# One normalisation block on VectorE, issued in two steps instead of one

## The chip, the cores and the metric

The kernel runs on one core of one Trainium2 chip. The metric is the device time of one execution in microseconds (us). Lower is better.

## What is computed

The input is eight sequences of 256 tokens with 128 features. They are layer-normalised, and the sum of three things is returned: the tokens, a windowed attention block, and a layer of routed experts with a shared expert. The attention is unusual, and it is where the change lies:

```
corr = dot(g, g) / (norm * norm + 1e-8), masked to a window of 128, then (corr + 1) / 2
denom = mean(corr over keys) + 0.5
fitness = 1 / (denom * sum over queries of 1 / denom)
attn = softmax(corr * fitness, masked)        # per head, 16 heads of width 8
out = (attn @ v) @ Wo.T + bo
experts: swiglu of 32 experts, top 4 per token, and a shared swiglu
```

The kernel does not build the softmax as such. It forms three sums per query and head: the plain sum of v in the window, the sum of corr times v, and the sum of corr squared times v. With a weight called alpha it combines them as (second * 2 * alpha + first) * alpha + plain, and it divides the result by the same combination of a column of ones.

## The kernel before

**Tiling.** The 2048 tokens are 16 tiles of 128. A chunk is four tiles, which is two sequences (`SEQS = 2`), so there are four chunks. After a long head, which normalises, projects and routes all the tokens, a loop runs over the chunks: three turns of a hardware loop and one written out behind it (`last_turn`). The feed-forward work of a chunk is 17 pairs of experts (`PAIRS`), and the attention work is 32 pairs of a sequence's head (`CHUNK_HEADS`).

**The order.** One turn is 16 slots long. A table `first_time` gives each kind of step a time in slots and a count; step k of a kind lies 16 / count slots after step k - 1 (0.93 of that for the expert steps). The table is sorted, and each engine walks the sorted list and issues only the kinds that it knows. The times of different engines are skewed against each other, and count only within an engine. Every engine works strictly in its order; the data dependences are semaphore waits.

**VectorE around the change.** The block of the change, `weigh`, comes once for each sequence, so twice a turn and eight times in all. For k = 0 the steps stand in this order: `denominator0`, `glu10`, `low8`, `weigh0`, `correlate22`, `correlate23`, `glu11`, `low9`, `correlate24`, `correlate25`, `glu12`. For k = 1: `denominator1`, `glu1`, `weigh1`, `correlate6`, `correlate7`, `glu2`, `low0`, the last six of them but `weigh1` being for the next chunk. In `last_turn` there is no next chunk, so nothing of it stands behind `weigh1`. Neither kind occurs in the head.

- `weigh` (lines 1005 to 1046) has a reciprocal of a PSUM bank (L1007), then alpha (L1011), the three instructions L1024, L1027 and L1030 that build the numerator in `num` and `num2`, then L1034, which adds `plain`, the reciprocal L1037, and L1040, which writes `attended` (a view of the buffer `outcome`). Each waits for the one before it (`own(j)`).
- `correlate` (L969) multiplies scores in PSUM by a damping tile, into `corr`. It needs the scores of TensorE and the window of GpSimd.
- `glu` (L990) multiplies silu(up1) by up3. It releases the gate of GpSimd (L601), and a TensorE bank.
- `low` (L960) makes the low part of a hidden tile.

**TensorE around the change.** For k = 0: `fit0` (L1235, L1236), `up1` of pair 11, `mix_corr4` and `mix_square4` (L1205), `score11` (L1182, L1184), `up3` of pair 11 (L1265 to L1267), `down7` (L1279 to L1281), `attend0` (L1242), `up1` of pair 12, `score12`, `add_attended0` (L1248), `up3` of pair 12, `down8`, `up1` of pair 13, `mix_corr5` and `mix_square5`. For k = 1: `up3` of pair 2, `attend1`, `up1` of pair 3, `score4`, `add_attended1`, `up3` of pair 3, `up1` of pair 4. `attend` transposes `attended` and waits for L1040:

```
if kind == "attend":
    pe.wait_ge(attended_ready.sem, attended_ready.after(c, k))
```

**ScalarE around the change.** For k = 0: `damp25`, `square22` (L747), `attend_keep0` (L762), `high10` (L738), `silu12` (L759), `damp26`. For k = 1: `damp9`, `square6`, `attend_keep1`, `y_keep0`, `high1`, `silu3`. `square22` needs `correlate22`; `attend_keep0` copies the result of `attend0`, and `add_attended0` waits for it.

**GpSimd around the change.** For k = 0: the gate of pair 10 (L601), the window of head 24 (L590, L592), the gate of pair 11, the windows of heads 25 and 26, the gate of pair 12. For k = 1, the window of head 9 falls beside the block.

**DMA.** All transfers are issued by the SP queue. None belongs to the steps that are changed.

Of the kernel before, what the change touches and what calls it, by code (L numbers as in the profile page):

```python
# [8 lines left out]
def windowed_attention_and_routed_experts(nc, tokens_in, project_in, bias_in, out_bias_in, attn_out_in,  # L9
# [17 lines left out]
    HEADS, HD = 16, 8  # L27
    SEQ_TILES = 2
# [7 lines left out]
    SEQS = CHUNK_TILES // SEQ_TILES  # L36
# [17 lines left out]
    with ctx:  # L54
# [117 lines left out]
        def flat(buf):  # L172
# [73 lines left out]
            "low": (5.54, PAIRS),  # L246
            "denominator": (12.31, SEQS),
            "weigh": (12.76, SEQS),
            "add_keep": (14.60, SEQS),
            "finish_keep": (23.77, 1),  # L250

# [522 lines left out]
        def _(dve):  # L774
# [165 lines left out]
            def run(turn, todo):  # L940
                for i, (kind, k, ahead) in enumerate(todo):
# [21 lines left out]
                    if kind == "correlate":  # L963

                        g, h = k // QUAD, k % QUAD
# [28 lines left out]
                    def own(j):  # L994

                        dve.wait_ge(norm_step.sem, norm_step.after(c, first + j))

                    if kind == "denominator":

                        dve.wait_ge(sums_kept.sem, sums_kept.after(c, 2 * k + 1))  # L1000
                        nc.vector.tensor_scalar(mean_d[:, :, :], sums[k][:, 0, :, :, HD], 1.0 / (4 * SEQ), 1.0,
                                                ALU.mult, ALU.add).then_inc(norm_step.sem, 1)
                        own(0)
                        nc.vector.reciprocal(inv[:, :, :], mean_d[:, :, :]).then_inc(fitted.sem, 1)
                    if kind == "weigh":
                        dve.wait_ge(tb_written["fit"].sem, tb_written["fit"].after(c, k))
                        nc.vector.reciprocal(total[:, :], TB[:, 0:HEADS]).then_inc(tb_read["fit"].sem, 1)  # L1007
                        dve.wait_ge(tb_read["fit"].sem, tb_read["fit"].after(c, k))
                        dve.wait_ge(fitted.sem, fitted.after(c, k))

                        nc.vector.scalar_tensor_tensor(  # L1011
                            out=alpha[:, :, :], in0=inv[:, :, :], scalar=0.25,
                            in1=total[:, :].unsqueeze(1).to_broadcast([P, SEQ_TILES, HEADS]),
                            op0=ALU.mult, op1=ALU.mult).then_inc(norm_step.sem, 1)
                        own(1)
                        M = SEQ_TILES * HEADS
                        a_b = alpha[:, :, :].rearrange("p t h -> p (t h)").unsqueeze(2).to_broadcast([P, M, HD + 1])

                        def rows(buf):
                            return buf.rearrange("p t h w -> p (t h) w")  # L1020

                        first_sum, second_sum = rows(sums[k][:, 0]), rows(sums[k][:, 1])

                        nc.vector.scalar_tensor_tensor(out=rows(num[:, :, :, :]), in0=second_sum, scalar=2.0, in1=a_b,  # L1024
                                                       op0=ALU.mult, op1=ALU.mult).then_inc(norm_step.sem, 1)
                        own(2)
                        nc.vector.tensor_tensor(rows(num2[:, :, :, :]), rows(num[:, :, :, :]), first_sum,  # L1027
                                                ALU.add).then_inc(norm_step.sem, 1)
                        own(3)
                        nc.vector.tensor_tensor(rows(num[:, :, :, :]), rows(num2[:, :, :, :]), a_b,  # L1030
                                                ALU.mult).then_inc(norm_step.sem, 1)
                        own(4)
                        dve.wait_ge(tb_read["plain"].sem, tb_read["plain"].after(c, k))
                        nc.vector.tensor_tensor(rows(num2[:, :, :, :]), rows(num[:, :, :, :]), rows(plain[k][:, :, :, :]),  # L1034
                                                ALU.add).then_inc(norm_step.sem, 1)
                        own(5)
                        nc.vector.reciprocal(inv_sum[:, :, :], num2[:, :, :, HD]).then_inc(norm_step.sem, 1)  # L1037
                        own(6)
                        dve.wait_ge(tb_written["attend"].sem, tb_written["attend"].after(c, k - 1))
                        nc.vector.tensor_tensor(  # L1040
                            attended[:, :, :].rearrange("p t (h w) -> p (t h) w", w=HD),
                            rows(num2[:, :, :, 0:HD]),
                            inv_sum[:, :, :].rearrange("p t h -> p (t h)").unsqueeze(2).to_broadcast([P, M, HD]),
                            ALU.mult).then_inc(attended_ready.sem, 1)
                        dve.wait_ge(attended_ready.sem, attended_ready.after(c, k))
                        dve.sem_inc(norm_step.sem, 1)
# [6 lines left out]
                    if kind == "finish_keep":  # L1053
# [6 lines left out]
                        dve.sem_inc(tb_read["finish"].sem, 1)  # L1060

            run(-1, head)
            dve.wait_ge(piece_low, len(pieces))
            with dve.Fori(0, CHUNKS - 1) as turn:
                run(turn, steps)
            run(CHUNKS - 1, last_turn)

        @block.tensor
# [268 lines left out]
```

## Time and profile before

| | us |
|---|---|
| median of 3 runs | 337.32 |
| lowest and highest | 337.03, 338.38 |
| the profiled execution | 337.57 |
| its span, from its first to its last instruction | 335.1 |

| engine | busy us | share of the span |
|---|---|---|
| TensorE (PE) | 279.6 | 83% |
| VectorE (DVE) | 280.8 | 84% |
| ScalarE (ACT) | 256.5 | 77% |
| GpSimd (POOL) | 229.2 | 68% |

The busy shares are means over the span. The first 80 us or so are the head, in which TensorE mostly waits; then come the turns. Times in the trace are counted from the first instruction of the span.

### The profile page before, as it was taken

To read this page: it belongs to the slowest core of one execution; us is meant where nothing else is said; L and a number is where in the kernel's file an instruction comes from. 1 tells how busy PE (TensorE), PEld (TensorE's weight loads), DVE (VectorE), ACT (ScalarE), POOL (GpSimd) and SP (SyncE) were. 2 spreads that over 40 slices of the span, in tenths; PEclk is the share of its full clock that TensorE was granted. 3 is DMA by queue.
4 is the path that set the end of the run, shared out by engine and by line. 5 is a ranking of instruction groups with operands and counts; after the bars stand their busy time and mean duration, and the time that the engine had idled before them with its cause. 6 is when DMAs were issued, how large, how long until landed. Compare 5 with 4: busy or idle time off the path is not lost.

```text
span 335.1 us, 8510 instructions
## 1 busy us (share of the span) xinstructions
PE 279.6 (83%) x2207; PEld 200.4 (60%) x2207; DVE 280.8 (84%) x524; ACT 256.5 (77%) x596; POOL 229.2 (68%) x383
## 2 busy tenths in 40 slices
PE   0476013987999999899999998999999999999973
PEld 0465001655676768576767675777677767767742
DVE  4888989488979898988879888979798889898982
ACT  1486807997897899698978987989679888977821
POOL 8204973268886896598758965987599579776810
PEclk9998555699999999999999999999999999999995
DMA  6901830479446666845673565477755646746100
GB/s 208 358 1 53 210 116 1 83 205 221 122 170 226 195 163 176 159 95 166 212 188 115 166 154 128 127 169 199 184 104 189 161 121 112 196 130 129 32 0 31
DMA packets 30727, 48.40 MB, mean 144 GB/s; under 512 B 3952, under 2 KB 11632, under 8 KB 30704
## 3 DMA queue, kind: packets, MB, share of 16 engines
q1 hardware_dynamic: 30704, 48.14, 53.2%
q8 instruction: 9, 0.15, 0.2%
q14 instruction: 14, 0.11, 0.1%
HBM read 44.58 MB, written 3.54 MB: 144 GB/s over the span
## 4 chain that ended last, share of the span: by engine, by line
PE 64%; DVE 24%; ACT 4%; issue 3%; DMA 3%; DVEq 0%; POOL 0%; ACTq 0%; SPq 0%; POOLq 0%
PE H L1265 10%; PE U L1205 10%; PE H L1267 8%; PE H L1266 8%; PE S L1182 5%; PE Y L1279 5%; PE Y L1280 4%; PE Y L1281 4%; PE TA L1218 2%; DMA planes_dram<-planes 2%; PE TB L1248 2%; DVE num L1030 2%; DVE alpha L1011 1%; DVE num L1027 1%; DVE num L1024 1%
## 5 line engine op out<-in xcount | busy, mean ns | idle before, releaser
L601 POOL TENSOR_TENSOR xT<-xT,up_stage 128x512 f32<-128x512 f32 x64 | 90.7, 1417 | 27.1 <-DVE xT L990 19.9
L590 POOL TENSOR_SCALAR_AFFINE_SELECT damp<-damp 128x256 f32<-128x256 f32 x128 | 64.2, 501 | 41.5 <-ACT damp L713 41.4
L969 DVE SCALAR_TENSOR_TENSOR corr<-damp,S 128x384 f32<-128x384 f32 x128 | 67.0, 548 | 11.7 <-POOL damp L592 6.5
L747 ACT ACTIVATE corr<-corr 128x384 f32<-128x384 f32 x128 | 65.7, 515 | 14.1 <-DVE corr L969 14.1
L711 ACT ACTIVATE damp<-row_log,key_log 128x256 f32<-128x256 f32 x128 | 64.2, 502 | 12.6 <-POOL key_log L576 11.7
L960 DVE TENSOR_TENSOR hidden_lo<-xT,hidden_hi 128x512 fp32r<-128x512 f32 x68 | 66.4, 976 | 1.0 <-ACT hidden_hi L738 0.9
L1265 PE MATMUL H<-x_hi,up_hi 128*128 (+1 forms) x136 | 62.1, 457 | 1.2 <-ACT xT L759 1.0
L990 DVE TENSOR_TENSOR xT<-xT,H 128x512 f32<-128x512 f32 x68 | 46.4, 682 | 12.4 <-PE H L1267 6.6
L1266 PE MATMUL H<-x_lo,up_hi 128*128 (+1 forms) x136 | 54.0, 397 | 0.0
L1267 PE MATMUL H<-x_hi,up_lo 128*128 (+1 forms) x136 | 53.9, 396 | 0.0
L713 ACT ACTIVATE damp<-row_log,key_log 128x128 f32<-128x128 f32 x128 | 50.3, 393 | 0.0
L738 ACT ACTIVATE hidden_hi<-xT 128x512 fp32r<-128x512 f32 x68 | 42.4, 624 | 9.8 <-PE Y L1281 8.6
L1205 PE MATMUL U<-corr,v 128*32 128x256 f32 (+1 forms) x1024 | 48.2, 329 | 0.0
L759 ACT ACTIVATE xT<-H 128x512 f32<-128x512 f32 x68 | 40.1, 589 | 10.1 <-PE H L1267 8.5
L592 POOL TENSOR_SCALAR_AFFINE_SELECT damp<-damp 128x128 f32<-128x128 f32 x128 | 45.1, 353 | 0.0
L1205 PEld LDWEIGHTS U<-corr,v 128*32 128x32 f32 x1024 | 28.7, 109 | 21.4 <-issue 9.5
L1265 PEld LDWEIGHTS H<-x_hi,up_hi 128*128 128x128 f32 x136 | 25.8, 189 | 10.4 <-issue 3.2
L1267 PEld LDWEIGHTS H<-x_hi,up_lo 128*128 128x128 f32 x136 | 25.8, 190 | 6.1
L1279 PE MATMUL Y<-hidden_hi,down_hi 128*128 128x512 f32 x68 | 28.3, 417 | 0.0
L1182 PE MATMUL S<-key_query 32*128 32x256 f32 x128 | 27.7, 390 | 0.7 <-DVE corr L969 0.7
L1266 PEld LDWEIGHTS H<-x_lo,up_hi 128*128 128x128 f32 x136 | 26.0, 191 | 2.4
L1280 PE MATMUL Y<-hidden_lo,down_hi 128*128 128x512 f32 x68 | 26.9, 396 | 0.0
(182 smaller groups left out, 421.6 us busy)
## 6 DMA issues: line engine op xcount, KB each, us to landing
row_log<-logs_dram SPq DMA_DIRECT2D x32, 512.0 KB, 5.6
up_stage<-gates_dram SPq DMA_DIRECT2D x128, 128.0 KB, 4.6
key_query<-planes_dram SPq DMA_DIRECT2D x48, 128.0 KB, 3.3
planes_dram<-planes SPq DMA_DIRECT2D x4, 512.0 KB, 6.2
up_stage<-up_in SPq DMA_DIRECT2D x2, 640.0 KB, 7.9
x<-tokens_in SPq DMA_DIRECT2D x4, 256.0 KB, 4.1
tokens_out<-x SPq DMA_DIRECT2D x4, 256.0 KB, 2.2
corr<-up_in SPq DMA_DIRECT2D x1, 768.0 KB, 6.9
```

Of the source, the lines that this page charges most:

```text
L590: nc.gpsimd.affine_select(out=t[:, 0:3:2, :], in_=t[:, 0:3:2, :], compare_op=ALU.is_ge, fill=outside, base=0, pattern=[[0, 2], [1, P]], ch ...
L601: nc.gpsimd.tensor_tensor(hidden[hidden_slot[k]], hidden[hidden_slot[k]], gate_row[slot][:, :], ALU.mult).then_inc(gated_done.sem, 1)
L711: nc.scalar.activation(damp[k % T_RING][:, 0:2, :], rows[:, :, h, :], ACT.Tanh, bias=key_log[s][:, 0, at:at + 1])
L713: nc.scalar.activation(damp[k % T_RING][:, 2, :], rows[:, 1, h, :], ACT.Tanh, bias=key_log[s][:, 1, at:at + 1]).then_inc(damped.sem, 1)
L747: nc.scalar.activation(corr2[g % 2][:, h, :], corr[g % 2][:, h, :], ACT.Square, scale=0.5).then_inc(squared2.sem, 1)
L960: nc.vector.tensor_tensor(hidden_lo[slot][:, :], hidden[slot][:, :], hidden_hi[slot][:, :].bitcast(f32), ALU.subtract).then_inc(low_done.s ...
L969: nc.vector.scalar_tensor_tensor(out=corr[g % 2][:, h, :], in0=damp[k % T_RING][:, :, :].rearrange("p a b -> p (a b)"), scalar=1.0, in1=S[ ...
L990: nc.vector.tensor_tensor(hidden[hidden_slot[k]], silu, H3[:, :], ALU.mult).then_inc(glu_done.sem, 1)
L1205: last = nc.tensor.matmul(U[h * COL_TILE:(h + 1) * COL_TILE, cols], pair, rhs, start=(power == 0 and t == 0 and side == 0), stop=(t == 1 a ...
L1265: nc.tensor.matmul(bank[:, :], up_hi[:, k, which, :], xs_hi, start=True, stop=False)
L1266: nc.tensor.matmul(bank[:, :], up_hi[:, k, which, :], xs_lo, start=False, stop=False)
L1267: nc.tensor.matmul(bank[:, :], up_lo[:, k, which, :], xs_hi, start=False, stop=True).then_inc(done.sem, 1)
```

## The change

`weigh` keeps its first five instructions, and the last three (L1034, L1037, L1040), with the waits that stand among them, become a step of their own, `settle`. It gets the time 13.30, which is 0.54 of a slot after `weigh`. In VectorE's order for k = 0 this puts `correlate22`, `correlate23` and `glu11` between `weigh0` and `settle0`. For k = 1 it puts `correlate6` and `correlate7` there (`settle1` comes at 5.30 of the next turn's count and `glu2` at 5.32). In `last_turn`, nothing comes between `weigh1` and `settle1`. No instruction is added or removed, and the other engines' orders are as before.

```
             "weigh": (12.76, SEQS),
+            "settle": (13.30, SEQS),
             "add_keep": (14.60, SEQS),
...
                         own(3)
                         nc.vector.tensor_tensor(rows(num[:, :, :, :]), rows(num2[:, :, :, :]), a_b,
                                                 ALU.mult).then_inc(norm_step.sem, 1)
+                    if kind == "settle":
                         own(4)
                         dve.wait_ge(tb_read["plain"].sem, tb_read["plain"].after(c, k))
                         nc.vector.tensor_tensor(rows(num2[:, :, :, :]), rows(num[:, :, :, :]), rows(plain[k][:, :, :, :]),
```

The helper `rows` and the number `M` move out of the branch, since both steps use them.

## Rows read from the trace of the kernel before

**Rows 1.** The page, busy time, share of the span and instructions of each engine.

```profile
PE 279.6 (83%) x2207; PEld 200.4 (60%) x2207; DVE 280.8 (84%) x524; ACT 256.5 (77%) x596; POOL 229.2 (68%) x383
```

**Rows 2.** Busy time by engine in one turn; then clock, DMA share, GB/s.

```profile
161.00:226.00 65.00, 63.57 (x526) 45.56 (x525) 56.74 (x98) 55.40 (x136) 50.37 (x88) 1.00 0.58 157
```

**Rows 3.** Waits of TensorE's matmuls, 84 to 333 us: total, times, longest.

```profile
PE TB L1242 <- DVE outcome L1040: 6.7, 7, 2.6
PE TB L1287 <- DVE x L1051: 0.6, 1, 0.6
```

**Rows 4.** Timeline of VectorE at k = 0 of chunk 1: start, duration.

```profile
168.72 1.42 DVE L1030 TENSOR_TENSOR num<-num,alpha 128x288 f32<-128x288 f32 x1
170.17 0.54 DVE L1034 TENSOR_TENSOR num<-num,plain 128x288 f32<-128x288 f32 x1
...
171.22 0.43 DVE L1040 TENSOR_TENSOR outcome<-num,inv_sum 128x256 f32<-128x256 f32 x1
172.04 1.02 DVE L969 SCALAR_TENSOR_TENSOR corr<-damp,S 128x384 f32<-128x384 f32 x2 [0.39 <-DVE outcome L1040]
172.98 0.68 DVE L990 TENSOR_TENSOR xT<-xT,H 128x512 f32<-128x512 f32 x1
173.57 0.69 DVE L960 TENSOR_TENSOR hidden_lo<-xT,hidden_hi 128x512 fp32r<-128x512 f32 x1
...
176.06 0.56 DVE L969 SCALAR_TENSOR_TENSOR corr<-damp,S 128x384 f32<-128x384 f32 x1 [1.33 <-POOL damp L592]
```

**Rows 5.** Timeline of TensorE at the same place.

```profile
170.82 0.39 PE L1281 MATMUL Y<-hidden_hi,down_lo 128*128 128x512 f32 x1
171.71 0.44 PE L1242 MATMUL TB<-ident,outcome 128*128 128x128 f32 x2 [0.49 <-DVE outcome L1040]
...
172.77 0.72 PE L1182 MATMUL S<-key_query 32*128 32x256 f32 x2
173.12 0.44 PE L1184 MATMUL S<-key_query 32*128 32x128 f32 x2
173.57 0.68 PE L1248 MATMUL TB<-wo,outcome 128*128 128x128 f32 x4
```

**Rows 6.** Timeline of GpSimd at the same place.

```profile
168.45 1.37 POOL L601 TENSOR_TENSOR xT<-xT,up_stage 128x512 f32<-128x512 f32 x1 [0.59 <-DMA up_stage<-gates_dram]
...
173.74 1.68 POOL L601 TENSOR_TENSOR xT<-xT,up_stage 128x512 f32<-128x512 f32 x1 [2.88 <-DVE xT L990]
```

**Rows 7.** VectorE, all eight instances: duration in ns, least, median, most.

```profile
L1030 DVE TENSOR_TENSOR num<-num,alpha x8: 457/458/1449, 104.8 to 325.9; 128x288 f32<-128x288 f32 x8
...
L1040 DVE TENSOR_TENSOR outcome<-num,inv_sum x8: 424/426/426, 106.2 to 327.3; 128x256 f32<-128x256 f32 x8
```

**Rows 8.** Timeline of ScalarE at k = 0 of chunk 1.

```profile
172.63 0.53 ACT L747 ACTIVATE corr<-corr 128x384 f32<-128x384 f32 x1 [2.38 <-DVE corr L969]
173.06 0.36 ACT L762 ACTIVATE outcome<-TB 128x256 f32<-128x256 f32 x1
```

**Rows 9.** Timeline of TensorE at k = 0 of chunk 0.

```profile
106.71 0.39 PE L1281 MATMUL Y<-hidden_hi,down_lo 128*128 128x512 f32 x1
106.94 0.38 PE L1242 MATMUL TB<-ident,outcome 128*128 128x128 f32 x2
```

**Rows 10.** Timeline of GpSimd at k = 0 of chunk 0.

```profile
106.83 1.28 POOL L601 TENSOR_TENSOR xT<-xT,up_stage 128x512 f32<-128x512 f32 x1 [2.92 <-DMA up_stage<-gates_dram]
```

**Rows 11.** Timeline of VectorE at k = 1 of chunk 0.

```profile
138.87 1.02 DVE L969 SCALAR_TENSOR_TENSOR corr<-damp,S 128x384 f32<-128x384 f32 x2 [0.39 <-POOL damp L592]
139.81 0.68 DVE L990 TENSOR_TENSOR xT<-xT,H 128x512 f32<-128x512 f32 x1
```

**Rows 12.** Timeline of TensorE at the same place.

```profile
138.54 0.44 PE L1242 MATMUL TB<-ident,outcome 128*128 128x128 f32 x2 [0.90 <-DVE outcome L1040]
...
141.39 0.40 PE L1267 MATMUL H<-x_hi,up_lo 128*128 x1
141.80 0.51 PE L1265 MATMUL H<-x_hi,up_hi 128*128 x1
```

More of the change, by code:

```diff
@@ L248, in windowed_attention_and_routed_experts @@
             "weigh": (12.76, SEQS),
+            "settle": (13.30, SEQS),
             "add_keep": (14.60, SEQS),
@@ L1004, in run, with rows @@
                         nc.vector.reciprocal(inv[:, :, :], mean_d[:, :, :]).then_inc(fitted.sem, 1)
+                    M = SEQ_TILES * HEADS
+                    def rows(buf):
+                        return buf.rearrange("p t h w -> p (t h) w")
                     if kind == "weigh":
@@ L1015, in run @@
                         own(1)
-                        M = SEQ_TILES * HEADS
                         a_b = alpha[:, :, :].rearrange("p t h -> p (t h)").unsqueeze(2).to_broadcast([P, M, HD + 1])
-                        def rows(buf):
-                            return buf.rearrange("p t h w -> p (t h) w")
                         first_sum, second_sum = rows(sums[k][:, 0]), rows(sums[k][:, 1])
@@ L1031, in run @@
                                                 ALU.mult).then_inc(norm_step.sem, 1)
+                    if kind == "settle":
                         own(4)
```

## The prediction

> **What bounds the kernel now.** I read the page first, for the shares of busy time. TensorE and VectorE are level there, at 83% and 84% of the span [rows 1], which says nothing of which one sets the end. So I cut out one turn with the view by stretches: in 65.0 us TensorE is busy 63.57 us, 98%, and VectorE 56.74 us, 87% [rows 2]. In the turns TensorE is the bound, with the full clock granted (1.00 in the same row, which is the 2.4 GHz level), so a microsecond that it loses there is lost from the end. Next the view of waits, to see where it does lose one. Over all four turns the largest entry of its matmuls is L1242, which is `attend`: 6.7 us in 7 waits, for L1040, the last instruction of the block that is changed; the next largest is 0.6 us [rows 3]. So the reader is to see that the only place at which TensorE waits to speak of is behind this block, and that it waits for the block's last instruction, not for its first. Last, the timelines of the engines around one block, to see what stands beside it.
>
> At k = 0 of chunk 1 L1040 runs from 171.22 to 171.65, and `attend0` starts at 171.71 [rows 4, 5]. TensorE's matmul before it began at 170.82, and the spacing in such a run of matmuls is 0.23 us (106.71 to 106.94 where nothing is waited for [rows 9]), so it could have gone on at 171.05. At k = 1 the wait is longer, 0.90 us in the row [rows 12].
>
> **The change part by part.** No instruction, wait or transfer is added or removed, so VectorE's own total stays. No DMA is moved, and the queues of SP and GpSimd keep their order. What moves is L1034, L1037 and L1040, behind two correlates and (at k = 0) a `glu`. TensorE's order is unchanged, so `attend` still stands ahead of `up1` of the next pair, the scores, `add_attended` and all that follows; everything there is queued behind L1040.
>
> *Step 1, k = 0: L1040 comes later by what is put before it.* The two correlates take 0.94 us (172.04 to the start of the next instruction at 172.98) and the `glu` 0.59 us (to 173.57) [rows 4], 1.53 us in all. Would they have to wait for their inputs? In the timeline of before the scores, `up3` and silu that they need are done by 170.5 us, and their windows by 167.9, while they would start at 170.17. So they run at once, but for the first of the eight blocks (below).
>
> *Step 2, k = 0: a wait for GpSimd that the block didn't have here.* `glu11` releases GpSimd's gate of pair 11. Before, it started 0.08 us after the `glu` ended (173.66 to 173.74), and its 1.68 us held 0.4 us of waiting for L960, which ran beside it [rows 4, 6]. Now the `glu` ends at about 171.8, L1034 starts at 171.70 and ends at 172.16, and the gate runs behind it for some 1.28 us (its duration undisturbed [rows 10]), to 173.4. L1040, due at 172.6, falls right into it. What that costs is not shown for L1040, which took 424 to 426 ns all eight times; but it is shown for L1030 of the same kind (two operands in SBUF), 457 ns at least and 1449 at most [rows 7]: at 168.72 it took 1.42 us, while a gate ran from 168.45 to 169.82, and ended 0.32 us behind it [rows 4, 6]. Bounds: nothing (the rows of L1040), or 0.65 us (L1040 ends 0.3 us behind the gate, at 173.7, and not at 173.05). I take 0.65, since L1030 is the nearer case: there a gate was running, and beside L1040 none was.
> The Trainium skill (SBUF — State Buffer, the section SBUF: two separate sides) has the pair of ports that VectorE and GpSimd share as an exclusive lock, which a VectorE instruction with two SBUF inputs needs and waits for until the other's instruction is over. By that rule the 0.65 us is due at every k = 0, as in the sum below; by the row of L1040 alone it would be nothing, and the sum 3 us less. The trace's 1.42 us for L1030 agrees with the rule.
> So L1040 ends at 173.7 and not 171.65, and `attend0` comes 2.0 us later (1.4 without the gate).
>
> *Step 3, k = 0: what TensorE gets back.* Before, two things behind `attend` were late too, because the correlates stood behind the block. The scores' second matmuls came 0.35 us after the first (172.77, 173.12), and `add_attended` another 0.45 us on (173.57) [rows 5]; it waited for L762, which ran 173.06 to 173.42, and that stood behind L747, which had waited 2.38 us for a correlate [rows 8]. Undisturbed, these two spacings are 0.22 and 0.15 us, as at the other scores in TensorE's timeline. With the correlates done early, up to 0.43 us is given back. L762 now starts right after `attend`, 0.5 us behind its start, and is done at +0.9 us, while `add_attended` is due at +1.45, so it no longer waits. I take 0.41. ScalarE stands idle ahead of L762 in place of L747; `high10` and `silu12` come later by about 1.3 us, less than TensorE itself, so nothing is waiting for them. Net per block: 2.0 - 0.4 = 1.6 us with the gate, 1.0 us without. VectorE itself is some 0.6 us late at `low9`, which is covered by the 1.33 us that it waited a little later for a window [rows 4]: that window stands behind the same gate, and comes earlier now.
>
> There are three such blocks (chunks 1 to 3): 3 x 1.6 = 4.8 us (3.0 without).
>
> *Step 4, the first block (k = 0 of chunk 0).* TensorE did not wait here (106.71 to 106.94 is the bare spacing [rows 9]), so every delay counts from 106.94. `glu11` now has to wait for `up3` of pair 11, over at 106.4, so it runs 106.45 to 107.05. A gate that waited for its transfer runs 106.83 to 108.11 [rows 10], so L1034 would end at 108.4 and L1040 at 109.3: `attend0` at 109.35, 2.4 us late, 2.2 net of a smaller gain at `add_attended`. Without the gate L1040 ends at 108.4 and the net is 1.3. If the next gate too comes between L1037 and L1040, it is 1.1 more. I take 2.2.
>
> *Step 5, k = 1 (chunks 0 to 2; in `last_turn` nothing comes between).* Only the two correlates are put before L1040: 0.94 us [rows 11]. The windows that they need were done by 134.3 us, long before. The gain at the scores and `add_attended` is the same 0.41, and a third wait gets shorter: `up1` of pair 4 started 0.41 us after the matmul before it and not 0.23 (141.39, 141.80 [rows 12]), held by a silu behind `y_keep`; that silu is now hardly later than before, so 0.17 more comes back. Net 0.94 - 0.41 - 0.17 = 0.36 us. A window of GpSimd (0.41 and 0.54 us) runs at 137.7 to 138.6 beside L1034; at most 0.3 us can be lost to it. I take 0.1: 0.45 us each, 3 x 0.45 = 1.35.
>
> *Does a later attend cost what it is later?* Between two blocks TensorE shows next to no wait, so it has no gap to catch up in. VectorE and ScalarE might have: but at the start of each block VectorE hangs on TensorE (a `glu` that waits for L1267 at k = 1; at k = 0 a copy that waited for L1205 at 160.29, and no gap since). A turn that is later on TensorE makes them later too. So the losses add up.
>
> **The sum.** 4.8 + 2.2 + 1.35 = 8.35 us on the profiled execution's 337.57, which is 345.9. That execution lies 0.25 us above the median of the runs, 337.32, so 345.7 us against that median. Of the 337.57 us, 335.1 are the span, and the 2.5 around it don't change.
>
> **The rivals.**
> *The gates don't hit L1040.* If a gate's transfer lands late, or the gate slips in before L1034, step 2 falls away: 3 x 1.0 + 1.3 + 3 x 0.36 = 5.4 us, 342.7. For it: before, gates waited for transfers (0.59 and 2.92 us in the rows [rows 6, 10]). Against: pair 11's rows were issued some 1.3 us behind pair 10's, which landed at 168.4, and the gate is now due at 171.9.
> *More knock-on.* Nothing of step 3 comes back, the second gate of step 4 hits, and the whole 0.94 us is lost at k = 1: 3 x 2.03 + 3.4 + 3 x 0.94 = 12.3 us, 349.6. It takes a ScalarE or GpSimd instruction that becomes late behind the idle time ahead of L762.
> *It is hidden anyway.* The correlates and the `glu` are 1.5 to 2 us earlier; if VectorE, ScalarE and GpSimd use that to arrive at the next block earlier against TensorE, each wait shrinks again until the turn is as before: 337 to 339 us. Against it is that the start of each block hangs on TensorE.
> *Faster.* The long idle of ScalarE behind the block (2.38 us [rows 8]) and of GpSimd (2.88 us [rows 6]) goes, since the correlates and the `glu` come first. If TensorE were really held by what these two deliver and `attend` could be late for free, the gains of step 3 and 5 alone would be left: 7 x 0.41 + 3 x 0.17 = 3.4 us, 333.9. It decides from the point at which `attend` is no longer the first thing that TensorE waits for; the row of 6.7 us in 7 waits against 0.6 for the next [rows 3] speaks against it.
>
> **How the numbers follow.** The forecast has a chance of 0.50, the gates missing L1040 0.25, more knock-on 0.06, hidden 0.12, faster 0.07. 0.5% of the time is 1.7 us, about what a measurement of this kernel can tell from no change. The first three are slower by more than that, and a small part of the fourth: slower 0.84. Same 0.10, faster 0.06. The range runs from 341.3, a little under the case without the gates (its 342.7 less what the recovered spacings might add), to 348.6, short of the worst sum; it leaves out the last two cases and most of the knock-on one.
>
> **What would show it right or wrong.** Right: TensorE's waits at L1242 grow from 6.7 to some 14 to 17 us and no other wait of it grows; the two correlates stand directly behind L1030; L1040 at k = 0 takes about 1 us and not 0.43, and ends just behind a gate; ScalarE's long wait moves from L747 to L762; a turn gets about 2 us longer than 65.0; the last turn's k = 1 is unchanged. Wrong: L1040 stays at 0.43 us (step 2), the scores and `add_attended` still show 0.35 and 0.45 us (step 3), or VectorE stops waiting for TensorE ahead of the block, so that `attend` comes earlier in the turn (the losses don't add up).

## The result and the profile after

The changed kernel takes 352.82 us (median of 4 runs, 351.06 to 354.48) against 337.85 for the kernel before beside it (337.03 to 339.57). The ratio is 1.0436, with a 95% interval of 1.0365 to 1.0506: 15 us slower. Slower was forecast, but as 345.7 us with 348.6 as the upper end, so the size was wrong by nearly a factor of two. Medians here and below are of all runs; a ratio and its interval leave out the slow runs of both kernels, those more than 1.5% above the fastest of the same kernel. The profiled executions differ by 13.5 us (337.57 and 351.06), and their spans by 14.0 (335.1 and 349.1); the trace is read against that.

In the changed kernel the lines have moved: `attend` is L1245, the block's last instruction (L1040 before) is L1043, the scores are L1185 and L1187, `add_attended` is L1251, and the up matmuls are L1268 to L1270. First the busy time in one turn, as in [rows 2], here from `fit0` of chunk 1 to that of chunk 2.

```profile
171.10:239.40 68.30, 64.11 (x526) 46.46 (x526) 57.78 (x98) 55.72 (x136) 50.87 (x87) 0.98 0.61 148
```

The turn is 68.3 us long and not 65.0. TensorE's busy time rose too, by 0.5 us for the same 526 matmuls, and its clock is 0.98 and not 1.00. Then TensorE's longest waits, as in [rows 3].

```profile
PE TB L1245 <- DVE outcome L1043: 17.0, 8, 2.6
PE TB L1290 <- DVE x L1054: 0.6, 1, 0.6
```

Its wait for the block grew from 6.7 to 17.0 us, and no other wait of its matmuls grew. That is 10.3 us of the 14.0. The timeline of VectorE at k = 0 of chunk 1, which answers to [rows 4], and of GpSimd's gate beside it, as in [rows 6]:

```profile
173.64 1.43 DVE L1032 TENSOR_TENSOR num<-num,alpha 128x288 f32<-128x288 f32 x1
174.99 1.00 DVE L970 SCALAR_TENSOR_TENSOR corr<-damp,S 128x384 f32<-128x384 f32 x2
175.92 0.68 DVE L991 TENSOR_TENSOR xT<-xT,H 128x512 f32<-128x512 f32 x1
176.52 0.45 DVE L1037 TENSOR_TENSOR num<-num,plain 128x288 f32<-128x288 f32 x1
177.00 0.35 DVE L1040 RECIPROCAL inv_sum<-num 128x32 f32<-128x32 f32 x1
177.47 0.89 DVE L1043 TENSOR_TENSOR outcome<-num,inv_sum 128x256 f32<-128x256 f32 x1
```

```profile
176.68 1.40 POOL L602 TENSOR_TENSOR xT<-xT,up_stage 128x512 f32<-128x512 f32 x1 [1.10 <-DVE xT L991]
```

The correlates and the `glu` run directly behind the first part, unhindered. L1043 takes 0.89 us where it took 0.43, and ends at 178.36, 0.28 us behind a gate that ended at 178.08. TensorE at the same place, as in [rows 5]:

```profile
175.56 0.39 PE L1284 MATMUL Y<-hidden_hi,down_lo 128*128 128x512 f32 x1
178.42 0.53 PE L1245 MATMUL TB<-ident,outcome 128*128 128x128 f32 x2 [2.48 <-DVE outcome L1043]
178.62 0.77 PE L1268 MATMUL H<-x_hi,up_hi 128*128 x1
179.18 0.63 PE L1269 MATMUL H<-x_lo,up_hi 128*128 x1
179.61 0.63 PE L1270 MATMUL H<-x_hi,up_lo 128*128 x1
180.17 0.58 PE L1185 MATMUL S<-key_query 32*128 32x256 f32 x2
180.55 0.30 PE L1187 MATMUL S<-key_query 32*128 32x128 f32 x2
180.78 1.22 PE L1251 MATMUL TB<-wo,outcome 128*128 128x128 f32 x4
```

Here is what the forecast lacks. Behind the wait nothing is waited for, and yet the three up matmuls come 0.56 and 0.43 us apart, and `add_attended` takes 1.22 us. In the kernel before the same three came 0.31 and 0.23 us apart, and `add_attended` took 0.68 us [rows 5]:

```profile
171.90 0.48 PE L1265 MATMUL H<-x_hi,up_hi 128*128 x1
172.21 0.39 PE L1266 MATMUL H<-x_lo,up_hi 128*128 x1
172.44 0.40 PE L1267 MATMUL H<-x_hi,up_lo 128*128 x1
```

The view by stretches says why (the third number from the end of a row is the granted clock): the idle time before `attend`, three stretches behind it, and, for comparison, the stretch behind the `attend` at k = 1.

```profile
175.80:178.40 2.60, 0.15 (x1) 0.00 (x0) 2.41 (x5) 0.29 (x1) 1.72 (x2) 1.00 1.00 258
178.40:179.60 1.20, 1.18 (x4) 1.00 (x5) 0.83 (x1) 0.61 (x2) 0.48 (x2) 0.60 0.96 159
179.60:180.80 1.20, 1.20 (x7) 0.52 (x5) 0.00 (x0) 0.82 (x3) 0.00 (x0) 0.50 0.79 157
180.80:182.00 1.20, 1.20 (x7) 1.20 (x6) 0.93 (x2) 1.20 (x5) 0.28 (x1) 0.50 0.41 73
182.00:183.00 1.00, 1.00 (x6) 0.84 (x5) 0.29 (x2) 1.00 (x3) 0.37 (x2) 0.98 0.00 0
...
143.80:145.00 1.20, 1.19 (x7) 0.79 (x9) 0.86 (x2) 0.72 (x2) 0.09 (x1) 1.00 1.23 208
```

TensorE stood idle for 2.48 us, came back, and worked for some 3.4 us at 0.50, its lower level of 1.2 GHz. The clock behaved so at all four blocks of k = 0 and at none of the three of k = 1 in the turns. Behind the last block, k = 1 of `last_turn`, it fell as well, as it did in the kernel before.

Where the 14.0 us lie, by sections from one `fit` on TensorE to the next (worked out from the starts of L1235 before and L1238 after):

| section | before, us | after, us | more by |
|---|---|---|---|
| start to the first `fit` (the head and part of the first turn) | 102.28 | 103.17 | 0.89 |
| k = 0 to k = 1, four of them | 30.75, 31.57, 31.60, 27.09 | 34.31, 34.70, 34.49, 30.25 | 12.74 |
| k = 1 to k = 0, three of them | 33.49, 33.48, 33.48 | 33.67, 33.62, 33.63 | 0.47 |
| last `fit` to the end | 11.36 | 11.26 | -0.10 |

### The profile page after: what moved, and what is told of

Read it like the earlier page. It is cut to its first block, busy times and chain, and to the rows that moved or that the text cites. A ratio compares the mean times of both kernels' runs of the same rounds, so it can differ in the third digit from the quotient of the medians.

```text
span 349.1 us, 8510 instructions
## 1 busy us (share of the span) xinstructions
PE 282.8 (81%) x2207; PEld 204.3 (59%) x2207; DVE 285.6 (82%) x524; ACT 258.3 (74%) x596; POOL 229.7 (66%) x383
## 4 chain that ended last, share of the span: by engine, by line
PE 64%; DVE 24%; ACT 4%; issue 4%; DMA 3%; DVEq 1%; ACTq 0%; SPq 0%
PE U L1208 11%; PE H L1268 10%; PE H L1270 8%; PE H L1269 8%; PE S L1185 5%; PE Y L1282 5%; PE Y L1283 4%; PE Y L1284 4%; PE TB L1251 2%; PE TA L1221 2%; DMA planes_dram<-planes 2%; DVE outcome L1043 2%; DVE num L1029 1%; DVE corr L970 1%; DVE corr L898 1%
## 5 line engine op out<-in xcount | busy, mean ns | idle before, releaser
L591 POOL TENSOR_SCALAR_AFFINE_SELECT damp<-damp 128x256 f32<-128x256 f32 x128 | 65.3, 510 | 50.9 <-ACT damp L714 50.2
L961 DVE TENSOR_TENSOR hidden_lo<-xT,hidden_hi 128x512 fp32r<-128x512 f32 x68 | 67.7, 996 | 1.9 <-DVE outcome L1043 0.9
L1268 PE MATMUL H<-x_hi,up_hi 128*128 (+1 forms) x136 | 63.8, 469 | 1.0 <-ACT xT L760 0.9
L1269 PE MATMUL H<-x_lo,up_hi 128*128 (+1 forms) x136 | 55.5, 408 | 0.0
L1270 PE MATMUL H<-x_hi,up_lo 128*128 (+1 forms) x136 | 55.4, 408 | 0.0
L739 ACT ACTIVATE hidden_hi<-xT 128x512 fp32r<-128x512 f32 x68 | 42.5, 625 | 16.7 <-PE Y L1284 15.5
L1268 PEld LDWEIGHTS H<-x_hi,up_hi 128*128 128x128 f32 x136 | 26.7, 196 | 8.4 <-issue 2.5
L1270 PEld LDWEIGHTS H<-x_hi,up_lo 128*128 128x128 f32 x136 | 26.9, 198 | 6.5
L1269 PEld LDWEIGHTS H<-x_lo,up_hi 128*128 128x128 f32 x136 | 27.1, 199 | 2.7
L1185 PE MATMUL S<-key_query 32*128 32x256 f32 x128 | 26.4, 402 | 0.7 <-DVE corr L970 0.7
```

Source lines behind the costliest of these rows:

```text
L591: nc.gpsimd.affine_select(out=t[:, 0:3:2, :], in_=t[:, 0:3:2, :], compare_op=ALU.is_ge, fill=outside, base=0, pattern=[[0, 2], [1, P]], ch ...
L961: nc.vector.tensor_tensor(hidden_lo[slot][:, :], hidden[slot][:, :], hidden_hi[slot][:, :].bitcast(f32), ALU.subtract).then_inc(low_done.s ...
L1268: nc.tensor.matmul(bank[:, :], up_hi[:, k, which, :], xs_hi, start=True, stop=False)
L1269: nc.tensor.matmul(bank[:, :], up_hi[:, k, which, :], xs_lo, start=False, stop=False)
L1270: nc.tensor.matmul(bank[:, :], up_lo[:, k, which, :], xs_hi, start=False, stop=True).then_inc(done.sem, 1)
```

## The experiments

In several of the kernels one execution differs from the next by up to 2%. Much of that can lie ahead of the blocks: the first `fit` starts anywhere from 100.9 to 106.4 us in the thirteen traces, though no edit touches what comes ahead of it. So the 0.89 us in the first line of the table above isn't put down to the change. The kernel before, run beside the experiments, had medians of 337.11 to 337.79 us. Where a time and a section of the trace are both given, the section is the sharper.

**Filling the idle time at k = 0.**

```
+                        take_tb()
+                        if k == 0:
+                            for _ in range(16):
+                                nc.tensor.transpose(TB[:, 3 * P:4 * P], ident[:, :], ident[:, :])
                         pe.wait_ge(attended_ready.sem, attended_ready.after(c, k))
-                        take_tb()
```

> The changed kernel, with sixteen extra transposes of the identity on TensorE into an unused part of the bank TB, ahead of its wait for the block at k = 0 (some 0.1 us each, 1.6 us of the 2.1 to 2.6 us that it stands idle there). They only fill idle time; the output is the same. Theory A (the part of the loss that the prediction missed is TensorE's clock, which is at 1.00 before the wait at k = 0 and at 0.50 to 0.60 for some 3.4 us behind it): the clock stays at 1.00, the waits for L1043 stay as long counted from the end of the work before them, a turn gets shorter by about 1.3 us, and the time falls from 352.8 to about 347.5 us. Theory B (the missed part is late work of ScalarE, GpSimd or a transfer behind the longer wait): the time stays at 352 to 354 us.

Measured: 347.89 us, ratio 1.0229 (1.0119 to 1.0339) to before. TensorE and its clock around `attend0` of chunk 1 (here L1248; the fill is L1245, and `attend` starts at 181.53):

```profile
179.30 1.91 PE L1245 MATMUL TB<-ident 128*128 128x128 f32 x16
181.53 0.44 PE L1248 MATMUL TB<-ident,outcome 128*128 128x128 f32 x2 [0.32 <-DVE outcome L1043]
181.72 0.48 PE L1271 MATMUL H<-x_hi,up_hi 128*128 x1
182.04 0.40 PE L1272 MATMUL H<-x_lo,up_hi 128*128 x1
182.27 0.40 PE L1273 MATMUL H<-x_hi,up_lo 128*128 x1
```

```profile
181.50:182.70 1.20, 1.17 (x7) 0.76 (x7) 0.83 (x1) 0.69 (x2) 0.48 (x2) 1.00 0.54 193
182.70:183.90 1.20, 1.20 (x10) 1.08 (x11) 0.63 (x2) 1.20 (x4) 0.00 (x0) 1.00 0.32 121
```

The same wait for the same block, but the clock stays at 1.00, and the matmuls are back at 0.32 and 0.23 us apart. The clock stays at 1.00 at all four blocks of k = 0. The four sections from k = 0 are 33.41, 32.69, 33.04 and 28.77 us, 6.9 us more than before; without the fill it was 12.74.

The profiled execution is the longest of the four runs, 349.58 us, with its first `fit` as late as 106.15 us, and in the first block the gates fall otherwise than in the changed kernel. So the comparison is sharper if each section is cut at `attend0`. The last column is the kernel of the next experiment, which has a fill at k = 1 as well.

| the four k = 0, us | before | changed | filled at k = 0 | filled at both |
|---|---|---|---|---|
| `fit0` to `attend0` | 4.66, 5.18, 5.21, 5.09 | 6.87, 7.28, 7.03, 7.06 | 7.47, 6.76, 7.12, 7.06 | 8.51, 6.77, 6.99, 7.07 |
| `attend0` to the next `fit` | 26.09, 26.38, 26.38, 21.99 | 27.44, 27.43, 27.47, 23.19 | 25.94, 25.93, 25.93, 21.71 | 25.93, 25.94, 25.94, 21.69 |

The second line is the stretch in which the clock falls, and the two filled kernels agree in it to 0.02 us. The fall costs 27.44 - 25.94 = 1.5 us there, likewise in the other three, 6.0 us in all. The rest of the changed kernel's loss is the bare delay: its four `attend0`s come 8.1 us later in all, and 1.35 us is given back behind them, which makes 6.7 us where the prediction had 7.0. That the fill takes the 6.0 us away also rules out that late work on ScalarE, on GpSimd or in a transfer made them. At one of the three blocks of k = 1, which had no fill and waited 1.81 us, the clock did fall, and that section was 35.21 us long against 33.73 for the other two.

**Filling both.** The same with ten transposes at k = 1 as well.

> The changed kernel with the extra transposes ahead of the wait at k = 0 (sixteen) and at k = 1 (ten). In the traces so far the clock fell also behind some waits of 1.7 to 1.8 us at k = 1, not in each. Theory A: with both filled it stays at 1.00 in all the turns, which leaves the bare delays, 7.3 us for the four blocks of k = 0 (2.08 - 0.42 for three, 2.0 for the first) and 0.5 for k = 1: 345 to 346 us, a narrower spread than with k = 0 alone filled. Theory B: no change against that run, 348 us or more.

Measured: 343.98 us, ratio 1.0182 (1.0145 to 1.0219). The clock is 1.00 behind all seven `attend`s in the turns. That is 1 to 2 us under the forecast of 345 to 346: 15 us of loss without fills, some 6 to 7 with them. The spread was to be narrower than with k = 0 alone filled, and is not: 342.04 to 348.90 us against 343.21 to 349.58. The profiled execution is the 348.90, in which the clock never fell in the turns, but the first `fit` came only at 106.38 us. In its first block L1037 and L1043 took 1.48 and 1.52 us, each beside a gate; a wait of 1.97 us was left behind the fill, and the clock stayed at 1.00 all the same.

**The wait made as long in the kernel before.** Extra multiplications ahead of L1030 at k = 0, two or four of them, with nothing split (the diff of the two; the four have `4` in its place):

```
+                        for i in range(2 if k == 0 else 0):
+                            nc.vector.tensor_tensor(rows(extra[i][:, :, :, :]), rows(num2[:, :, :, :]), second_sum, ALU.mult)
                         nc.vector.tensor_tensor(rows(num[:, :, :, :]), rows(num2[:, :, :, :]), a_b,
```

> The kernel before, not the changed one, with two extra multiplications of 128x288 ahead of L1030 at k = 0, into tiles that nothing reads (0.49 us each, so the block ends 1.0 us later). No split, no correlate or glu comes earlier. Theory A: TensorE's wait at k = 0 becomes about 1.5 us, as long as waits behind which the clock stayed at 1.00, so each block costs the 1.0 us that it is later: 4 x 1.0, 341 to 342 us. If VectorE catches up in part, down to 339.

Measured: 341.61 us, ratio 1.0074 (1.0027 to 1.0122). The time is as forecast, but in the trace the clock did fall behind one of the four waits, 1.48 us long.

> The same with four extra multiplications, so that the block ends 2.0 us later and TensorE waits some 2.5 us at k = 0. Theory A: the clock falls behind the wait, as in the changed kernel, and costs another 1.3 us a block: 4 x (2.0 + 1.3), 350 to 351 us, so the second pair of multiplications costs more than twice what the first does. Theory B or a plain sum: twice the loss of the run with two, 345 to 346 us.

Measured: 352.46 us (four runs, 347.12 to 353.10). The traces say what each pair costs. With two, the four `attend0`s come 3.2 us later in all, and the stretches behind them are 1.7 us longer, with one fall of the clock. With four, they come 6.7 us later, and the stretches behind are 7.5 us longer, with a fall in each. So the second pair delays by as much as the first, 3.5 us, and costs 9.2 us in all against the first one's 4.9. With four, the timeline of TensorE and its clock behind `attend0` of chunk 1:

```profile
177.79 0.44 PE L1245 MATMUL TB<-ident,outcome 128*128 128x128 f32 x2 [2.49 <-DVE outcome L1043]
...
179.79 1.22 PE L1251 MATMUL TB<-wo,outcome 128*128 128x128 f32 x4
```

```profile
177.70:179.00 1.30, 1.21 (x6) 0.81 (x6) 0.91 (x3) 0.29 (x1) 0.00 (x0) 1.00 0.94 120
179.00:180.20 1.20, 1.20 (x6) 0.92 (x7) 1.20 (x3) 1.20 (x4) 0.38 (x1) 0.60 0.11 12
180.20:181.40 1.20, 1.20 (x6) 1.10 (x6) 0.60 (x2) 1.20 (x4) 1.20 (x1) 0.50 0.00 0
```

A delay of another origin, with no correlate, `glu` or gate moved, brings the same fall of the clock. So it is the wait that does it and not the split. At this block it falls later than in the changed kernel, 1.5 us after `attend` began against 0.2.

**Each half alone.** At k = 1 alone (`settle0` put at 12.77), and at k = 0 alone (`settle1` at 20.77):

> The split at k = 1 alone; at k = 0 settle stands directly behind weigh, as before. Theory A, from the two traces (fit to fit from k = 1 to k = 0 got longer by 0.15 us): 3 x 0.15, so 337.8 to 338.3 us, not to be told from before. The prediction's step 5: 3 x 0.45, 338.9 us. Theory B: slower by 3 us or more.

Measured: 340.62 us, ratio 1.0124 (1.0022 to 1.0226), but its four runs are 337.68, 342.75, 342.68 and 338.56. The profiled one is the first, with 1.00 behind every `attend` in the turns, and sections of 33.67, 33.60 and 33.67 us from k = 1, 0.49 us more than before for all three. The median meets the condition of the rival, 3 us or more, and the profiled execution that of Theory A. What the 5 us between the two pairs of runs are isn't in a trace. Falls at k = 1, seen in three other traces and each worth some 1.5 us, could be it, and so could the stretch ahead of the first `fit`, which alone varies by 5.5 us between traces; neither is shown.

> The split at k = 0 alone; at k = 1 settle stands directly behind weigh. Theory A: nearly the whole loss, 351.5 to 353 us, since the wait at k = 0 is the one behind which the clock falls. The rival that the two kinds of block add to each other (the later state of one makes the other worse): clearly less, under 350 us.

Measured: 349.73 us, ratio 1.0394 (1.0310 to 1.0478), about 2 us under the forecast. That is just under the 350 us which the rival had as its limit, and the medians can't decide it: 12.3 and 3.2 us over before make 15.5, as much as the whole loss. The sections can. With the split at k = 0 alone the four from k = 0 are 12.3 us longer than before (12.74 with both), and with the split at k = 1 alone the three from k = 1 are 0.5 us longer (0.47 with both). The two add up.

**`settle` ahead of the `glu`** (13.15 for 13.30).

> The changed kernel with settle at 13.15 instead of 13.30: at k = 0 it stands behind the two correlates and ahead of the glu, and k = 1 is as in the changed kernel. Theory A: L1043 comes 0.94 us later than before instead of 2.0, and no gate runs beside it, so the wait at k = 0 is about 1.5 us, as long as the wait at k = 1 of the changed kernel, behind which the clock stayed at 1.00. The loss per block is then 0.94 - 0.41 = 0.5 us (1.0 for the first), some 3.0 us in all with k = 1: 340 to 341 us. If the clock falls all the same: 345 to 346 us. Theory B (any block that ends late upsets the other engines): most of the 15 us stays, 348 us or more.

Measured: 343.81 us, ratio 1.0157 (1.0060 to 1.0253), 3 us over the forecast. In chunks 1 to 3 L1043 is back at 424 to 425 ns, so no gate meets it; the waits at k = 0 are 1.21, 0.98 and 1.18 us, the clock is 1.00, and the sections are only 0.31, 0.08 and 0.49 us longer than before. In the first block L1043 took 1.50 us, beside a gate that had waited for its transfer. That k = 0 block waited 2.07 us, and the first of k = 1 1.72 us, and behind these two the clock fell (sections 3.4 and 1.7 us longer).

**TensorE's `attend` later.** On the kernel before and on the changed one, `attend` at 12.20 and `add_attended` at 12.70, each behind the next set of up matmuls:

```
-            "attend": (12.06, SEQS),
-            "add_attended": (12.42, SEQS),
+            "attend": (12.20, SEQS),
+            "add_attended": (12.70, SEQS),
```

> The changed kernel with the same two moves on TensorE. Theory A: the wait at k = 0 shrinks from 2.6 to some 1.9 us; if the clock then stays at 1.00 the time falls by 4 x (0.7 + 1.3) and 3 x 0.7, to 342 to 344 us; if it still falls, to 348. Theory B: TensorE's place doesn't matter, 350 us or more.

Measured: 343.11 us, ratio 1.0132 (1.0019 to 1.0245). The waits at k = 0 are 1.34 to 1.68 us and the clock stays at 1.00 there: 9.7 us less than the changed kernel. At one of the three of k = 1, behind 1.02 us, it fell.

> The kernel before with TensorE's attend moved behind the next up1 (12.06 to 12.20) and add_attended behind the next up3 (12.42 to 12.70); the block on VectorE is whole. The wait at k = 0 (0.5 to 0.65 us) should vanish behind the 0.7 us of up1, the wait at k = 1 (1.05 us) fall to some 0.3, and the wait of add_attended for its copy go. 0.5 us at k = 0 and 0.9 at k = 1, three or four of each: 332 to 335 us. If ScalarE's order, in which the copy now stands idle longer, becomes the bound: 337 or more.

Measured: 338.42 us, ratio 1.0020 (0.9974 to 1.0067): no gain, where 332 to 335 us had been forecast. TensorE's longest waits there:

```profile
PE TB L1242 <- DVE outcome L1040: 3.0, 3, 2.6
PE S L1182 <- DVE corr L969: 2.7, 6, 0.5
PE H L1265 <- DVE xT L990: 1.1, 7, 0.2
```

But for the last one, which the move doesn't reach, the wait for the block is down to 0.4 us, and TensorE waits for the correlates and the `glu` behind it instead: 4.2 us in all three, where before it was 4.1 us for the block alone. Its turn is 65.1 us as before. So it looks as if VectorE's whole stretch, from the `glu` ahead of the block to that behind it, sets the pace there, and `attend` was only the first to show it.

**Both moves together.** `settle` at 13.15 with the late `attend`; and that with `attend` at 12.35, `add_attended` at 13.10 and ScalarE's copy at 13.95.

> settle at 13.15 (behind the two correlates, ahead of the glu), and on TensorE attend behind the next up1 (12.20) and add_attended behind the next up3 (12.70). In the run with the late attend alone, on the whole block, TensorE's wait only moved to the scores, which need the correlates behind the block; here the correlates come first, so the attend can be late and the scores are not held. From the sections of the earlier traces, fit to fit: 31.8 us from k = 0 and 33.6 from k = 1 with settle at 13.15, each 0.7 us less for the later attend: 31.1 and 32.9 against 31.57 and 33.48 before. Seven sections, some 3.5 to 4 us: 333 to 335 us, if no clock falls. The rival, that another engine takes up the wait: 337 to 339.

Measured: 339.13 us, ratio 1.0041 (1.0013 to 1.0069).

> As the last, with attend behind the next scores as well (12.35), add_attended behind down8 and the second up1 (13.10), and ScalarE's copy of attend moved behind silu12 (13.95). The wait at k = 0 should be nothing and at k = 1 some 0.6 us. Another 0.3 us a section: 331 to 334 us. The rival, ScalarE or VectorE being the bound by then: no better than the last.

Measured: 338.51 us, ratio 1.0016 (0.9983 to 1.0050). Both forecasts, 333 to 335 and 331 to 334 us, missed, and neither kernel beats the one before. The clock is 1.00 behind every `attend` in the turns, and the sections are 31.4 to 31.6 us from k = 0 in chunks 1 and 2 and 33.4 to 33.5 from k = 1, as before to 0.3 us (the first of all is 1.1 us longer): the split costs next to nothing any more, but it brings nothing either. In the later of the two, the longest waits of TensorE are

```profile
PE TB L1245 <- DVE outcome L1043: 5.2, 6, 2.6
PE H L1268 <- DVE xT L991: 4.2, 7, 0.6
```

and the second is again the `glu` behind the block.

## Why the prediction was wrong, step by step

**Step 1, the delay by what is put first (1.53 us): right.** The correlates and the `glu` ran at once, 174.99 to 176.52.

**Step 2, the gate beside the block's last instruction (0.65 us): right in kind, a little large.** In chunk 1 L1043 took 0.89 us, 0.46 more than its 0.43, and ended 0.28 us behind the gate; at the four blocks of k = 0 it took 0.89, 0.89, 1.16 and 0.98 us. With `settle` ahead of the `glu` it was back at 0.42 in all but the first block. The sum of steps 1 and 2 was a later `attend` by 2.0 us; from `fit0` to `attend0` it was later by 2.1, 1.8 and 2.0 us in chunks 1 to 3. The Trainium skill (SBUF — State Buffer, the section SBUF: two separate sides) has a VectorE instruction with two SBUF inputs wait for a GpSimd instruction that reads SBUF. The trace agrees, with 0.89 us here.

**Step 3, what TensorE gets back (0.41 us) at k = 0: this is the step that failed.** It took the matmuls behind `attend` at the spacing that they have elsewhere, and so put the price of what a longer wait does to the clock at nothing, without a reason. From `attend0` to `add_attended0` of chunk 1 it was to shrink from 1.86 to 1.45 us; it grew to 2.36, because the clock had fallen to 0.50. With the idle time filled it is 1.44, as forecast. Over the four blocks of k = 0 (steps 3 and 4) the prediction had 4.8 + 2.2 = 7.0 us. Measured are 12.74 us: 6.7 of delay less what came back, and 6.0 of clock, 1.5 a block. So the mechanism of the delay was right, and the term that was missing is the clock. The signs that the prediction named tell the same. TensorE's waits at L1245 are 17.0 us, forecast as 14 to 17, and L1043 takes about 1 us; but a turn got 3.3 us longer and not 2.

It could have been read from the trace of before. Its last block waits 2.60 us as well, and the clock in the two stretches behind that `attend` is 0.62 and 0.50:

```profile
327.70:328.80 1.10, 0.52 (x2) 0.20 (x3) 0.00 (x0) 0.50 (x2) 0.00 (x0) 0.62 0.00 0
328.80:330.00 1.20, 1.17 (x4) 0.93 (x4) 0.00 (x0) 0.37 (x1) 0.00 (x0) 0.50 0.00 0
```

There, `add_attended` takes 1.20 us (L1248, 328.83), and in the turns 0.68. The prediction's own times give waits of some 2.6 us at k = 0 of chunks 1 to 3 (171.05 to 173.7) and 2.4 in the first, and it did not look at what follows such a wait.

**Step 4, the first block (2.2 us): the size fits, the mechanism differed in part.** Here no gate waited for its transfer beside the block; the gate that `glu11` releases met the last instruction (L1043, 0.89 us). `attend0` came 2.21 us later, forecast as 2.4, and 0.15 is given back where the clock doesn't fall; the 1.5 us of clock come on top. Which gate falls where differs between executions: in the kernel filled at both, and in that with `settle` ahead of the `glu`, the late gate was there.

**Step 5, k = 1 (1.35 us): right in kind, too large by 0.9 in the trace.** `attend` came 0.83 us later (5.50 to 6.33, from `fit1`), the copy's and the scores' waits gave back 0.42 (1.86 to 1.44), and the silu's wait went. 0.47 us for three blocks. The runs with the split at k = 1 alone spread over 5 us, though, and in three other traces the clock fell at one k = 1 block each, so in some executions it costs more.

**That the losses add up: right.** No section showed a catching up, and the sections of the two halves alone sum to the whole.

**The rivals.** "Hidden anyway" and "faster" are refuted by the 15 us, and "the gates don't hit L1040" by the 0.89 to 1.16 us of L1043. "More knock-on" came nearest in size (349.6), but its cause, a late instruction of ScalarE or GpSimd, is not what happened.

What stays open is where the limit lies, as the clock falls behind one wait and not behind another of the same length (see below), and what the slower runs with the split at k = 1 alone are made of.

## What to carry to other kernels

When an edit makes a wait of TensorE longer, price the clock behind it as well as the wait: look for a wait of that length anywhere in the trace, and read the granted clock in the stretch that follows. An instruction for which a saturated engine stands still should not be put behind others on its own engine, however much these others are wanted too. And a wait at the head of a queue may hide equal ones behind it: moving only the waiting step gave nothing here.

## What the runs showed of the hardware

TensorE's clock fell from 1.00 to 0.50 behind its idle times at `attend`. Each fall in the turns lasted 3.4 us of full work and cost some 1.5 us; one, with four multiplications, lasted 6.8 us and cost 2.9. It fell behind all twelve waits of 1.98 to 2.49 us that no fill shortened: at every k = 0 of the changed kernel and of the split at k = 0 alone, at the first with `settle` ahead of the `glu`, and at three with four multiplications. The last block's wait, 2.6 us in most traces, had a fall in all of them, in some while TensorE still waited. Of the 28 waits of 1.0 to 1.8 us it fell behind five: one of 1.81 (the filled kernel), 1.72 (`settle` ahead of the `glu`), 1.48 (two multiplications), 1.11 (four) and 1.02 us (the late `attend` on the changed kernel), and not behind others as long or longer. It fell behind none that was shorter. So the length of the wait alone doesn't decide it, and the fall itself came 0.1 to 2.0 us after `attend` had begun. The Trainium skill (TensorE: Matmul & The Clock Gate, Part 1: The HAM clock gate) has the moment of a change depend on where the chip's own free-running measure happens to stand, so that it differs from run to run of one kernel; that waits of one length go both ways agrees with it. Sixteen transposes of 0.12 us in the idle time kept it at 1.00 at all eight blocks of k = 0 that had them.
